# A first stage with five channels of 24 rows per product, a variance by VectorE, and x stored in long runs

## The diff under test

The stage now packs five channels on 120 partitions (5 groups of 24 rows, none empty): 26 channel positions, the last group having 24 channels. The free axis becomes (image group, column, image of the group, channel), so that the moving operand of a product is four runs of 96 elements. The variance: ScalarE squares, VectorE reduces over the channels, and one product per quarter sums over the groups. Root, reciprocal and sign are done once on all 384 columns. The centred x stays in its layout; in the loop GpSimd multiplies one channel position by 1/std into a ring of three padded buffers. ScalarE applies sign and bias to the accumulator in PSUM in two halves, VectorE adds it to x. The loops are written out. The constants of routing load in this stage. x stays in SBUF; route0_phase stores it in four transfers, one per image group, with 9984 bytes per partition in one run, and loads a tile in five transfers, one per channel group, in pieces of 26 channels (104 bytes).

```diff
-CGS, CIN, RPAD = 4, 32, 32
+CGS, CIN = 5, 26
+CP = CGS * SIDE
-KLEN = TAPS * P
-WRING = 4
+KLEN = TAPS * CP
+WRING, NRING = 4, 3
...
         @block.gpsimd
         def _(pool):
...
+            pool.wait_ge(rstd_ready, 1)
+            for i in range(CIN):
+                if i >= NRING:
+                    pool.wait_ge(split_ready, i - NRING + 1)
+                nc.gpsimd.tensor_tensor(nrm[0:CP, i % NRING, :, HALO:HALO + SIDE, :].rearrange("p g w t -> p g (w t)"),
+                                        cen[0:CP, :, i].rearrange("p (g n) -> p g n", g=IMAGE_GROUPS),
+                                        rstd[0:CP, :].rearrange("p (g n) -> p g n", g=IMAGE_GROUPS), ALU.mult).then_inc(normed, 1)
...
         @block.scalar
+            def square(q):
+                act.wait_ge(centred, q + 1)
+                nc.scalar.activation(sq[0:CP, quarter(q), 0:LAST_CIN], cen[0:CP, quarter(q), 0:LAST_CIN], ACT.Square)
+                nc.scalar.activation(sq[0:LAST_P, quarter(q), LAST_CIN:CIN], cen[0:LAST_P, quarter(q), LAST_CIN:CIN], ACT.Square
+                                     ).then_inc(squared, 1)
+            def scale_out(i):
+                act.wait_ge(acc_ready, i + 1)
+                acc = ps[i % 4][0:CP, 0:NW].rearrange("p (a b t) -> p a b t", b=2, t=IG)
+                for odd in range(2):
+                    ins = nc.scalar.activation(acc[:, :, odd, :], acc[:, :, odd, :], ACT.Identity, bias=bias[0:CP, i:i + 1],
+                                               scale=osign[0:CP, (i + odd) % 2:(i + odd) % 2 + 1])
+                ins.then_inc(scaled, 1)
...
+            for i in range(CIN):
+                if i + 1 < CIN:
+                    if i + 1 >= 2:
+                        high_w(i + 1)
+                    high_x(i + 1)
+                if i:
+                    scale_out(i - 1)
...
         @block.tensor
-                for c in range(CIN):
-
-                    ins = nc.tensor.matmul(ps_stat[q][:, 0:Q], mean_w[:], sq[:, q * Q:(q + 1) * Q, c], start=c == 0, stop=c == CIN - 1)
-                ins.then_inc(var_summed, 1)
+                pe.wait_ge(var_summed, q + 1)
+                nc.tensor.matmul(ps_stat[q][0:CP, Q:2 * Q], mean_w[0:CP], part[0:CP, quarter(q)], start=True, stop=True
+                                 ).then_inc(var_ready, 1)
...
+            for i in range(CIN):
+                h = i % 2
+                pe.wait_ge(split_ready, i + 1)
+                if i >= 4:
+                    pe.wait_ge(acc_free, i - 3)
+                parts = ((wh, ph), (wl, ph), (wh, pl))
+                for n in range(3 * TAPS):
+                    kw, (w, v) = n // 3, parts[n % 3]
...
         @block.vector
+            def sum_squares(q):
+                dve.wait_ge(squared, q + 1)
+                nc.vector.tensor_reduce(part[0:CP, quarter(q)], sq[0:CP, quarter(q), :], AX.X, ALU.add).then_inc(var_summed, 1)
+            def add_out(i):
+                dve.wait_ge(scaled, i + 1)
+                nc.vector.tensor_tensor(x[0:CP, :, i], ps[i % 4][0:CP, 0:NW], x[0:CP, :, i], ALU.add).then_inc(acc_free, 1)
...
+            low_w(0)
+            low_w(1)
+            low_x(0)
+            for i in range(CIN):
+                if i + 1 < CIN:
+                    if i + 1 >= 2:
+                        low_w(i + 1)
+                    low_x(i + 1)
+                if i:
+                    add_out(i - 1)
...
+        def store_x(eng, ig):
+            eng.dma_start(x1d[ig].rearrange("g h w t c -> (g h) (w t c)"),
+                          c0_x[0:CP, ig * SIDE * IG:(ig + 1) * SIDE * IG, :].rearrange("p n c -> p (n c)")).then_inc(x_out[ig], 16)
...
+            store_x(sp, 0)
             def load(ig, q):
-                for row in range(px // SIDE):
-                    sp.dma_start(r.x[row * SIDE:(row + 1) * SIDE, bass.ds(QT * ig + q, 1)].rearrange("p a t c -> p (a t) c"),
-                                 src[ROWS * q + row].rearrange("(n w) c -> w n c", w=SIDE)[:, bass.ds(IG * ig, IG), :]
+                if q == 0:
+                    sp.wait_ge(x_out[ig], 16)
+                if ig:
+                    sp.wait_ge(ro.norm.applied, QT * (ig - 1) + q + 1)
+                for cg in range(CGS):
+                    cw = CIN if cg < CGS - 1 else LAST_CIN
+                    sp.dma_start(r.x[0:pixels(q), QT * ig + q, :, cg * CIN:cg * CIN + cw],
+                                 x1d[ig, cg, ROWS * q:ROWS * q + pixels(q) // SIDE].rearrange("h w t c -> (h w) t c")[:, :, 0:cw]
                                  ).then_inc(x_in[q], 16)
...
         @block.scalar
+            act.wait_ge(x_out[0], 16)
+            for ig in range(1, IMAGE_GROUPS):
+                store_x(act, ig)
```

More of the change, by code:

```diff
@@ L168, in conv0_phase @@
+        x_in = [sem(f"c0_x_in{i}") for i in range(4)]
         w_in = [sem(f"c0_w_in{i}") for i in range(WRING)]
[L169 to L172, removed]
@@ L174, in conv0_phase @@
         Q = NW // 4
-        PER_STORE = 8
+        quarter = lambda q: slice(q * Q, (q + 1) * Q)
         block = ctx.enter_context(nc.Block())
[L178 to L187, removed]
@@ L191, in _ @@
             for q in range(4):
[L192 to L200, removed]
@@ L224, in _ @@
[L224 to L239, removed]
@@ new lines, in _ @@
+            for q in range(4):
+                square(q)
+            act.wait_ge(var_eps, 1)
+            nc.scalar.activation(rstd[0:CP], rstd[0:CP], ACT.Sqrt).then_inc(std_ready, 1)
+            for i in range(2):
+                high_w(i)
+            act.wait_ge(cleared, 3)
+            high_x(0)
+            act.wait_ge(consts_in, 48)
+            for i in range(CIN):
[5 more added lines that the diff above has]
+                    scale_out(i - 1)
@@ L243, in _ @@
+            scale_out(CIN - 1)
         @block.tensor
@@ L257, in variance @@
-                ins.then_inc(var_summed, 1)
-            mean(0)
-            mean(1)
-            for q in range(4):
[L262 to L270, removed]
-                    parts = ((wl, ph), (wh, pl), (wh, ph))
-                    for n in range(3 * TAPS):
-                        kw, (w, v) = n // 3, parts[n % 3]
-                        ins = nc.tensor.matmul(ps[s][:, 0:NW], w[:, h, kw * P:(kw + 1) * P], v[:, h, :, kw:kw + SIDE],
-                                               start=n == 0, stop=n == 3 * TAPS - 1)
-                    ins.then_inc(acc_ready, 1)
+                pe.wait_ge(var_summed, q + 1)
@@ L328, in turn @@
-            def turn(it, last):
-                step = Chain(dve, chain, base + 2 * WRING * it)
-                for s in range(WRING):
-                    i = WRING * it + s
-                    if not (last and s == WRING - 1):
-                        split(i + 1, s + 1)
-                    dve.wait_ge(acc_ready, i + 3)
-                    step.after(nc.vector.scalar_tensor_tensor(tmp[:, s % 2, :], ps[s][:, 0:NW], osign[:, s % 2:s % 2 + 1],
-                                                              check[:, 1, :], ALU.mult, ALU.mult))
-                    dve.sem_inc(acc_free, 1)
-                    xr = x[:, :, bass.ds(i, 1)].rearrange("p n a -> p (n a)")
-                    step.after(nc.vector.scalar_tensor_tensor(xr, tmp[:, s % 2, :], bias[:, bass.ds(i, 1)], xr, ALU.add, ALU.add))
-                    dve.sem_inc(x1_ready, 1)
@@ L715, in load_weights @@
                 weights_load(wt, sp, io, 0, w_in)
-            groups(sp, load, load_weights)
-            sp.wait_ge(blank_in, 16)
+            for q in range(QT):
+                load(0, q)
+            load_weights()
+            for ig in range(1, IMAGE_GROUPS):
+                for q in range(QT):
+                    load(ig, q)
             route_store_tails(ro, sp)
```

231 lines of the change are left out of this document (122 added, 109 removed).

## The program it belongs to

```
h  = layernorm over the 128 channels of each pixel (eps 1e-6)
x  = x + conv7x7_depthwise(h, codebook[idx] * signs) + bias      # the changed stage
t  = layernorm(x); logits = t @ Wg; the two best of 8 experts, softmax weights
x  = x + sum over the 2 experts of w * (silu(t @ W1[e]) @ W2[e])
then a second layer: an up/down-sampling filter, and 8 gated experts again
```

## Baseline

| | us |
|---|---|
| median of 3 runs | 1706.17 (1702.29 to 1706.92) |
| the profiled execution | 1699.62 |
| its span, first to last instruction | 1697.8 |
| TensorE busy | 1194.1 (70%) |
| VectorE busy | 1033.7 (61%) |
| GpSimd busy | 712.3 (42%) |
| ScalarE busy | 646.2 (38%) |

### Profiler output for the unedited kernel

The page is one execution under the profiler, slowest core; times in us unless marked ns, Lnnn a source line. Parts: engine busy times, 40 slices in busy tenths (PEclk is TensorE's granted clock), DMA queues, the critical chain, the costliest instruction groups (busy, mean ns, idle before and its releaser), DMA issues. The chain is left out here.

```text
span 1697.8 us, 31607 instructions
## 1 busy us (share of the span) xinstructions
PE 1194.1 (70%) x6568; PEld 950.2 (56%) x6569; DVE 1033.7 (61%) x3853; ACT 646.2 (38%) x1259; POOL 712.3 (42%) x680
## 2 busy tenths in 40 slices
PE   4799903122230999999974998889897099999840
PEld 4799902122120899999972555455454077777730
DVE  7677704344345566666646577676755477777755
ACT  4233303232231444444433364464655134444320
POOL 0100004565655344444435156464655545555530
PEclk9899955555555999999997999989998589999985
DMA  5033297121111222222215002121111122222239
GB/s 203 22 97 108 76 111 280 52 61 49 52 37 41 66 63 61 63 61 61 63 47 173 14 25 75 29 58 44 29 30 31 41 75 77 75 75 75 72 104 268
DMA packets 139199, 129.25 MB, mean 76 GB/s; under 512 B 56291, under 2 KB 119012, under 8 KB 138214
## 3 DMA queue, kind: packets, MB, share of 16 engines
q1 hardware_dynamic: 89396, 79.76, 17.5%
q0 software_dynamic: 19968, 39.44, 7.1%
q10 hardware_dynamic: 29778, 9.45, 2.7%
HBM read 78.66 MB, written 50.99 MB: 76 GB/s over the span
## 5 line engine op out<-in xcount | busy, mean ns | idle before, releaser
L626 POOL DMA_INDIRECT routed<-r_xn,r_slot x320 | 340.8, 1065 | 308.8 <-DVEq L615 195.1
L855 POOL DMA_INDIRECT answers<-e_y,e_dest x304 | 291.1, 957 | 343.9 <-ACT e_y L954 262.6
L1004 DVE COPY e_ht<-e_ps_ht 128x512 f32<-128x512 f32 (+1 forms) x304 | 169.7, 558 | 175.9 <-PE e_ps_ht L891 161.1
L899 PE MATMUL e_ps_y<-w,e_ht 128*128 x1824 | 257.8, 278 | 13.3 <-DVE e_ht L1004 8.0
L899 PEld LDWEIGHTS e_ps_y<-w,e_ht 128*128 128x128 f32 x1824 | 227.8, 192 | 19.5 <-issue 18.1
L954 ACT ACTIVATE e_y<-e_ps_y,e_weight 128x128 f32<-128x128 f32 x304 | 112.0, 368 | 216.6 <-issue 109.6
L1170 PE MATMUL c_pz<-c_c,down 116*120 116x512 f32 (+1 forms) x392 | 192.4, 607 | 0.0
L891 PE MATMUL e_ps_ht<-ident,e_h 128*128 128x128 f32 x912 | 150.8, 274 | 4.3 <-DVE e_h L990 4.0
L881 PE MATMUL e_ps_h<-w1h,e_xl 128*128 x308 | 151.0, 490 | 1.3 <-DVE e_xl L982 0.7
L891 PEld LDWEIGHTS e_ps_ht<-ident,e_h 128*128 128x128 f32 x912 | 115.7, 141 | 53.3 <-issue 9.0
L1144 PE MATMUL c_py<-c_xh,gl 121*116 121x512 f32 (+1 forms) x196 | 117.2, 598 | 36.3 <-DVE c_xl L1254 31.4
(11 more groups left out here) (140 smaller groups left out, 2446.6 us busy)
## 6 DMA issues: line engine op xcount, KB each, us to landing
e_xg<-routed SPq DMA_DIRECT2D x318, 66.0 KB
answers<-answers SPq DMA_DIRECT2D x32, 480.0 KB
c_w<-in_w SPq DMA_DIRECT2D x32, 448.0 KB
c_x<-in_xh SPq DMA_DIRECT2D x4, 1536.0 KB
routed<-r_xn,r_slot POOLq DMA_INDIRECT x320
answers<-e_y,e_dest POOLq DMA_INDIRECT x304
x<-x SPq DMA_DIRECT2D x96, 48.0 KB
w1l<-in_w SPq DMA_DIRECT2D x2, 2048.0 KB, 10.8
```

Source lines behind the costliest of these rows:

```text
L626: ro.nc.gpsimd.indirect_dma_start(ro.xs, bass.IndirectOffsetOnAxis(ap=ro.slot[0:px, q, c:c + 1], axis=0), ro.xn[0:px, q, k, t, :], None).t ...
L855: nc.gpsimd.indirect_dma_start(ys, bass.IndirectOffsetOnAxis(ap=dest[:, s:s + 1], axis=0), y[:, s, :], None).then_inc(stored[s], 16)
L899: ins = nc.tensor.matmul(ps_y[s % 2][:, 0:P], ht[:, s % 2, c * P:(c + 1) * P], wt.w2[:, bass.ds(w + c * P, P)], start=c == 0, stop=c == ch ...
L1004: nc.vector.tensor_copy(ht[:, s % 2, :], ps_ht[s % 2][:, 0:HID]).then_inc(ht_ready, 1)
```

## A guess before measuring

Opening, convolution loop (TensorE) and hand-over (DMA) were taken to follow one another. Gains of 28.1, 34.3 and 29.4, routing 0, sum to 91.8 us: 1607.8, or 1614 from the median; own ends 1600 to 1625, with rivals 1600 to 1640.

## Measured

New time over old: 0.961, so faster.

The changed kernel takes 1635.25 us (median of 10 runs), the kernel before 1702.83 (10 runs beside them): a ratio of 0.961, interval 0.958 to 0.963, so 68 us less. The forecast was 1614 with a range of 1600 to 1640. The direction and the range held, the range only with the rivals' share of it: the forecast's own ends were 1600 and 1625. The gain was put at 91.8 us and is 70.4 by the profiles (spans of 1697.8 and 1627.4). The 21 us between them are the subject of what follows.

The account below looks back on a forecast made before the run.

Parts of the forecast that it names:

- x in at 7.3: Opening: the first quarter of x lands at 7.3 us, against 7.71 in the kernel before, so VectorE's first reduction can start.
- the 0.7 us for the second quarter: Opening: 0.7 us allowed after VectorE's first reduction for the second quarter of x to land.
- The start collision: Start of the loop: VectorE and GpSimd instructions alternate on one port, adding 3 us before the first product at 52.0.
- Rival 2: Opening: centring and squares follow strided prices (4.8 and 5.0 us), 9 to 10 us more, 1624; chance 0.10.
- the surcharge that I had read off the 512-column products: Loop: contiguous 512-column products take 0.021 to 0.027 us over their 0.213, so a 384-column slot becomes 0.181 over 0.160.
- rival 1: Loop: GpSimd becomes the bound, holding the port against VectorE's two subtractions; 15 us more, 1629; chance 0.12.
- the term of 2.1 us for sharing: Hand-over: 2.1 us for the tile loads sharing the DMA engines with the three stores ScalarE issues.
- rival 3: Hand-over: short loads crawl behind the long stores until these land, delaying the second tile; 13 us more, 1627; chance 0.12.
- 21 as the sign: Hand-over: sign that would confirm the forecast, last product to the second tile's measuring near 21 us.
- The other terms: Hand-over: barrier 1.0, one store landing 7.1, ten load issues 5.4, landing of the last load 3.8 us.
- price nothing: Routing stage: loads in 104-byte pieces, 2.3 to 3.9 us a tile, stay covered; 0 us, ends 0 and +10.
- Rival 4: Routing stage: 104-byte loads pace it, making the kernel slower than before; 1706 us and more; chance 0.03.

## Review

### Why the prediction was right in direction and 21 us off in size

The range of 1600 to 1640 held because it had taken in the rivals: 1635 lies 10 us outside the forecast's own ends, and the 3.2 us that the loop won beyond the forecast hid a part of what the transfers lost.

**Opening: the step "x in at 7.3" failed, and with it the 0.7 us for the second quarter.** The step took the landing from the loads of 128 partitions in the earlier trace rows and lowered it for fewer bytes. The loads of 120 partitions run at half the rate here, so the first quarter comes at 9.26 and the next ones 6 us apart. The rest of the step's working was a little dear: with x at full rate the first product stands at 49.7, 2.3 us ahead of the forecast 52.0; at half rate it stands at 55.8. The start collision was priced 3 us on top of 2.4; from the scaled 1/std to the first product it is 4.6 us in all, and the x subtraction there takes 1.67 us instead of 0.65, as the lock in the earlier trace rows had it. Rival 2 (strided prices) didn't happen.

**Loop: right in mechanism, 3.2 us better.** The slot went to 0.1755, just under the low end of 0.176, because four runs cost nothing against one; the surcharge that I had read off the 512-column products was 0.006 too large. A channel is 3.69 us (forecast 3.80), no fourth channel is longer, and behind the first channels nothing waits for GpSimd (rival 1). The slow start costs 2.0 us (the first channel takes 5.64), as the 1.9 of the sum had it.

**Hand-over: the term of 2.1 us for sharing failed; rival 3 came true.** With the stores behind, the hand-over is 19.2 us, so the sharing cost 10.5 and not 2.1, and the stretch from the last product to the second tile's measuring is 31.5 us where I had named 21 as the sign; the rival, at 13 us on top of the 2.1, was priced too high. The other terms were 17.3 in sum: ten issues cost 0.93 us each there and not the 0.54 of 96 pieces, 3.9 more, and the landing behind the tenth 1.8 and not 3.8. I had worked out the rival's price from the slope in the earlier trace rows and gave it 0.12, with "only 3.5 MB of stores" against it. That is no argument: the loads in question were issued within 2 us of them, no piece of them moved for the first 4 us, and the first ten were on the path.

**Routing stage: "price nothing" failed, within its own end of +10.** The stage is 3 to 8 us longer by repetition. The cover that I named (loads issued five tiles ahead) held in the changed kernel, since no tile behind the second waits for its load in it. What it missed is that the stage grows with the pieces all the same; by what path stays open. Rival 4 (loads that pace the stage) didn't come near: even at double the pieces the stage is 302 us.

**The rest** is 3.4 us longer in the pair of profiles. In repeated profiles it was 1149.9 before and 1156.1 after, 1151 to 1171 in the other kernels with the change, whose chips differ. Whether the change has a part in it stays open.

In sum: 3.8 us lost in the opening, 10.3 in the hand-over, 7.1 in the routing stage and 3.4 behind it, less 3.2 won in the loop, are the 21.4 us. None of the losses was among the prices of the computing engines' instructions; the first two are transfers, the third comes with the shape of the loads by a path that no run shows, and the last is unexplained.

### What to carry to other kernels

Price a moved or reshaped transfer by rows of the same shape, partitions included: bytes alone missed a factor of two here, and padding 120 rows to 128 gave it back. Loads that the next step waits for should be issued ahead of bulk stores that nobody waits for: beside them they came 10.5 us later here, though on another queue. When runs are traded between a store and its loads, the short side can cost something even where no tile waits for it; and rivals that hit different stretches can come true together, so their prices add to the forecast instead of replacing it.

### What the runs showed of the hardware that was not expected

- While x was loaded as 120 partitions the DMA moved 203 GB/s, and as 128 partitions 387, with rows of 9984 bytes both times; a store of 1170 KB on 120 partitions took 6.9 us and one of 1248 KB on 128 took 4.4. Three stores on 120 partitions went from 205 GB/s to 338 once short loads ran beside them.
- Issuing a load of 480 pieces took SyncE 1.29 us beside three long stores and 0.93 without them.
- A product of 384 columns takes the same 0.175 us with four runs as with one, and 0.194 with sixteen; the surcharge over 0.160 that is left isn't one of runs, nor of the size of the weights (96 or 120 rows or columns).
